# Cross attention in plain fp32: four heads at once in row and column groups, one exponential per five key tiles

**Trace summary.** The page is one execution under the profiler, slowest core; times in us unless marked ns, Lnnn a source line. Parts: engine busy times, 40 slices in busy tenths (PEclk is TensorE's granted clock), DMA queues, the critical chain, the costliest instruction groups (busy, mean ns, idle before and its releaser), DMA issues. The chain is left out here.

```text
span 2552.3 us, 48251 instructions
## 1 busy us (share of the span) xinstructions
PE 2439.3 (96%) x17768; PEld 2177.6 (85%) x17768; DVE 1766.0 (69%) x2948; ACT 1312.4 (51%) x3000; POOL 488.0 (19%) x414
## 2 busy tenths in 40 slices
PE   7999999999999999999999999999968999969998
PEld 6889999999999999999999999999956888847776
DVE  7567777777777777777777777777756555547776
ACT  3345555555555555545555555555543333346665
POOL 0311111111111111111111111111113344214443
PEclk9999999999999999999999999999968999969999
DMA  7645554555554555554555555455447989523331
GB/s 224 208 120 130 130 134 113 129 131 128 133 128 121 126 131 128 132 125 128 125 130 129 130 123 132 123 129 130 121 117 162 182 188 188 124 82 119 124 115 59
DMA packets 275409, 340.11 MB, mean 133 GB/s; under 512 B 122718, under 2 KB 182782, under 8 KB 275198
## 3 DMA queue, kind: packets, MB, share of 16 engines
q1 hardware_dynamic: 273366, 335.60, 52.3%
q10 hardware_dynamic: 1832, 1.60, 0.2%
HBM read 135.64 MB, written 59.46 MB: 76 GB/s over the span
## 5 line engine op out<-in xcount | busy, mean ns | idle before, releaser
L740 DVE TENSOR_TENSOR c_parted<-c_prob,c_parted 128x600 fp32r<-128x600 f32 x512 | 400.6, 783 | 363.6 <-ACT c_prob L686 363.6
L864 PE MATMUL c_mix<-c_parted,c_v 120*66 120x200 f32 (+1 forms) x3072 | 544.5, 270 | 0.7 <-DVE c_parted L740 0.7
L849 PEld LDWEIGHTS c_pair<-c_q_stack,c_k_stack 100*120 100x120 f32 (+1 forms) x3072 | 517.4, 186 | 11.0 <-issue 6.4
L849 PE MATMUL c_pair<-c_q_stack,c_k_stack 100*120 100x100 f32 (+1 forms) x3072 | 519.7, 227 | 6.5 <-DVE c_parted L740 5.1
L726 DVE TENSOR_REDUCE c_peak<-c_pair 100x1 f32<-100x724 f32 x512 | 456.6, 907 | 55.0 <-PE c_pair L811 39.6
L682 ACT ACTIVATE c_parted<-c_pair 128x600 fp32r<-128x600 f32 x512 | 344.4, 673 | 283.6 <-PE c_pair L849 283.4
L864 PEld LDWEIGHTS c_mix<-c_parted,c_v 120*66 120x66 f32 (+1 forms) x3072 | 418.1, 140 | 3.1 <-DVE c_parted L740 0.9
L664 ACT ACTIVATE c_v<-c_work 120x512 fp32r<-120x512 f32 (+1 forms) x192 | 115.6, 602 | 442.2 <-PE c_work L91 442.2
L686 ACT ACTIVATE c_prob<-c_pair 128x600 f32<-128x600 f32 x512 | 341.8, 667 | 0.0
L617 POOL TENSOR_TENSOR c_ct_lo<-e_stage,c_ct_hi 128x722 fp32r<-128x722 f32 x64 | 111.8, 1747 | 747.1 <-ACT c_ct_hi L650 747.1
L811 PE MATMUL c_pair<-c_k_stack,c_q_stack 96*100 96x362 f32 x1024 | 254.0, 329 | 0.0
(11 more groups left out here) (199 smaller groups left out, 5101.2 us busy)
## 6 DMA issues: line engine op xcount, KB each, us to landing
c_k_stack<-c_k_hi SPq DMA_DIRECT2D x1024, 90.2 KB, 2.1
e_stage<-in_ctx SPq DMA_DIRECT2D x32, 1444.0 KB, 6.3
c_k_stack<-c_k_lo SPq DMA_DIRECT2D x512, 90.2 KB, 2.1
c_q_stack<-q_parts SPq DMA_DIRECT2D x192, 100.0 KB, 2.4
mix_parts<-w_mixed SPq DMA_DIRECT2D x64, 200.0 KB, 3.2
p_table_space<-mix_parts SPq DMA_DIRECT2D x22, 512.0 KB, 6.1
r_x_rows<-in_x SPq DMA_DIRECT2D x25, 256.0 KB, 5.7
x<-r_x_biased SPq DMA_DIRECT2D x25, 256.0 KB, 4.3
```

Source lines behind the costliest of these rows:

```text
L740: dve.tensor_tensor(p[:, :, 1, :], prob[i % 2][:], p[:, :, 0, :], ALU.subtract).then_inc(p_lo_done, 1)
L849: return pe.matmul(pair[i % 2][0:r, t // (CT // 2), col:col + S], k_stack[:, i, c_cols(t)], q_stack[:, i, :], start=True, stop=True)
L864: return pe.matmul(mix[g % 2][0:VW, at * 2 * S:(at + 1) * 2 * S], v[0:r, t, i, :], parted[i % PR][0:r, t, :, :].rearrange("p a s -> p (a s)"),
```

**Timings so far.**

| what | value |
|---|---|
| busy, whole span | PE 2439.3 us (96%), DVE 1766.0, ACT 1312.4, POOL 488.0 |
| window 700 to 1150 us (cross attention) | PE 450.00 us, DVE 333.54, ACT 242.05, POOL 59.40; clock 1.00; DMA share 0.51 |
| window 1880 to 1960 us (end of cross, start of rows) | PE 53.75 us of 80; clock 0.69 |
| DVE subtraction for the low probabilities, L740 | 512 times, 400.6 us, 783 ns each |
| DVE peak of one head, L726, 100x724 | 512 times, 456.6 us, 907 ns each |
| ACT exponentials of a head, L682 and L686, 128x600 | 512 times each, 344.4 and 341.8 us |
| PE key matmuls, L89, from first to last of the even batches' | 111.4 to 1784.4 us |

**Reference program.**

```python
def _L0_xattn_ref(q, k, v, wq, bq, wk, bk, wv, bv, wo, bo):
    qh = (q @ wq + bq).reshape(b, -1, H, HD).transpose(0, 2, 1, 3)
    kh = (k @ wk + bk).reshape(b, -1, H, HD).transpose(0, 2, 1, 3)
    vh = (v @ wv + bv).reshape(b, -1, H, HD).transpose(0, 2, 1, 3)
    scores = jax.nn.softmax(jnp.einsum('bhqd,bhkd->bhqk', qh, kh), axis=-1)
    attn = jnp.einsum('bhqk,bhkd->bhqd', scores, vh)
    concat = attn.transpose(0, 2, 1, 3).reshape(b, -1, H * HD)
    return concat @ wo + bo
...
x = x + jnp.tanh(g_xattn[0]) * _L0_xattn_ref(_layernorm(x, axis=-1), ctx_1024, ctx_1024, L0_xattn_wq, ...)
x = x + jnp.tanh(g_ffn[0]) * _L0_ffn_ref(_layernorm(x, axis=-1), L0_ffn_g_info, L0_ffn_W_qkv, L0_ffn_W_proj, L0_ffn_b_proj)
```

**Modification.** Keys, queries and values stay fp32 and are not split or stacked. Four heads sit on the four groups of 32 partitions: their score matmuls are issued one after the other on four row groups into four banks (`quad`), the mix on four column groups of one bank. Peaks are taken for four heads and half of the keys at a time; the peak is subtracted by a two-row matmul. One ACT exponential takes five key tiles of four heads (24 tiles, five rounds a batch). POOL adds the probabilities of a group's tiles, and a matmul with ones sums them over partitions. DVE divides, adds the value bias and the finished attention is stored once; the rows stage loads it and no longer joins anything. The peaks and the scores of all rounds use the one set of four banks.

```diff
-        k_stack = m.sb("k_stack", [SROWS, H, C], F32R)
-        q_stack = m.sb("q_stack", [SROWS, H, S], F32R)
-        v = m.sb("v", [P, CT, H, VW], F32R)
-        prob = [m.sb(f"prob{i}", [P, CT, S]) for i in range(2)]
-        parted = [m.sb(f"parted{i}", [P, CT, 2, S], F32R) for i in range(PR)]
...
+CHUNK = 5
+TILES_IN_ORDER = [(g, t) for g in range(KT) for t in range(CT)]
+ROUNDS = [TILES_IN_ORDER[i:i + CHUNK] for i in range(0, KT * CT, CHUNK)]
+NR = len(ROUNDS)
+PEAKS = 2 * KT
+PROB_BUFS = 3
+VALUES_A_PEAK = len(VALUE_PARTS) // PEAKS
+KEYS_A_ROUND = (6, 6, 7, 7, 6)
+SUMS_AFTER = {3: 0, 4: 1}
...
+        keys = [m.sb(f"keys{i}", [P, KT, C]) for i in range(2)]
+        queries = [m.sb(f"queries{i}", [P, KT, S]) for i in range(2)]
+        values = [m.sb(f"values{i}", [P, CT, D]) for i in range(2)]
+        shift = m.sb("shift", [P, KT, S], F32R)
+        shift_rows = m.sb("shift_rows", [P, 2, C_FIRST], F32R)
+        prob = [m.sb(f"prob{i}", [P, HPT, CHUNK, S]) for i in range(PROB_BUFS)]
+        added = [m.sb(f"added{i}", [P, HPT, S]) for i in range(2)]
+        ones = m.sb("ones", [P, HD])
+        inverse = m.sb("inverse", [P, KT * S])
...
+        quad = m.ps("quad", [P, HPT, 512])
+        mix, sums = m.ps("mix", [P, 512]), m.ps("sums", [P, 512])
...
+            def store_attn(b):
+                sp.wait_ge(attn_done, b + 1)
+                sp.dma_start(attn_dram.rearrange("(k p) n -> p k n", p=P)[:, :, b * S:(b + 1) * S], attn[b % 2][:]
+                             ).then_inc(cross_w.attn_stored[b % 2], 16)
...
+            def add_probs(b, r):
+                pool.wait_ge(exp_done, rounds_before(b, r) + 1)
+                for g in groups_in(r):
+                    total = added[g % 2][0:C_FIRST, :, :]
+                    slots = of_group(r, g)
+                    if ROUNDS[r][slots[0]][1] == 0:
+                        if b * KT + g >= 2:
+                            pool.wait_ge(sums_full, b * KT + g - 1)
+                        first, slots = slots[0], slots[1:]
+                        left = prob[rounds_before(b, r) % PROB_BUFS][0:C_FIRST, :, first, :]
+                    else:
+                        left = total
+                    for i in slots:
+                        if left is total:
+                            pool.wait_ge(add_step, steps[0])
+                        pool.tensor_tensor(total, left, prob[rounds_before(b, r) % PROB_BUFS][0:C_FIRST, :, i, :],
+                                           ALU.add).then_inc(add_step, 1)
+                        steps[0] += 1
+                        left = total
+                pool.wait_ge(add_step, steps[0])
+                pool.sem_inc(added_done, 1)
...
+            def shift_out(b, g):
+                act.wait_ge(shift_full, b * KT + g + 1)
+                act.activation(shift[:, g, :], mix[:, g * S:(g + 1) * S], ACT.Copy, scale=-1.0).then_inc(shift_done, 1)
+            def exponentials(b, r):
+                n = rounds_before(b, r)
+                act.wait_ge(scores_full, n + 1)
+                if n >= PROB_BUFS:
+                    act.wait_ge(mix_done, n - PROB_BUFS + 1)
+                    act.wait_ge(added_done, n - PROB_BUFS + 1)
+                cols = len(ROUNDS[r]) * S
+                act.activation(prob[n % PROB_BUFS][0:C_FIRST, :, 0:len(ROUNDS[r]), :].rearrange("p j t s -> p j (t s)"),
+                               quad[0:C_FIRST, :, 0:cols], ACT.Exp).then_inc(exp_done, 1)
...
+            def keys_out(b, i):
+                n, half = divmod(i, 2)
+                cols = HALVES[half]
+                dve.wait_ge(work_full, use_of_key(b, i) + 1)
+                dve.tensor_scalar(keys[b % 2][:, n, cols], work[use_of_key(b, i) % 2][:, 0:cols.stop - cols.start],
+                                  key_bias[:, n:n + 1], None, ALU.add).then_inc(key_done, 1)
+            def find_peak(b, n):
+                g, half = divmod(n, 2)
+                dve.wait_ge(peak_full, peaks_before(b, n) + 1)
+                if half:
+                    dve.tensor_reduce(half_peak[:, half, :], quad[0:S, :, 0:PEAK_COLS], AX.X, ALU.max
+                                      ).then_inc(peak_read, 1)
+                    dve.wait_ge(peak_read, peaks_before(b, n) + 1)
+                    if b and g == 0:
+                        dve.wait_ge(shift_full, b * KT)
+                    dve.tensor_tensor(peak[:, g, 0:P:HD], half_peak[:, 0, :], half_peak[:, 1, :], ALU.max
                                       ).then_inc(peak_done, 1)
+                else:
+                    if n or b:
+                        dve.wait_ge(peak_done, b * KT + g)
+                    dve.tensor_reduce(half_peak[:, half, :], quad[0:S, :, 0:PEAK_COLS], AX.X, ALU.max
+                                      ).then_inc(peak_read, 1)
+            def finish(b):
+                dve.wait_ge(sums_full, (b + 1) * KT)
+                dve.reciprocal(inverse[:], sums[:, 0:KT * S]).then_inc(attn_step, 1)
+                dve.wait_ge(attn_step, 2 * b + 1)
+                if b >= 2:
+                    dve.wait_ge(cross_w.attn_stored[b % 2], 16 * (b // 2))
+                flat = attn[b % 2][:].rearrange("p k s -> p (k s)")
+                dve.tensor_tensor(flat, mix[:, 0:KT * S], inverse[:], ALU.mult).then_inc(attn_step, 1)
+                dve.wait_ge(attn_step, 2 * b + 2)
+                dve.tensor_tensor(attn[b % 2][:], attn[b % 2][:], repeated(cross_w.value_bias[:].unsqueeze(2), 2, S), ALU.add
+                                  ).then_inc(attn_done, 1)
...
+            def peak_scores(b, n):
+                g, half = divmod(n, 2)
+                if n == 0:
+                    pe.wait_ge(q_in[b % 2], 16 * (b // 2 + 1))
+                    if b:
+                        pe.wait_ge(exp_done, rounds_before(b, 0))
+                else:
+                    pe.wait_ge(peak_read, peaks_before(b, n))
+                if half == 0:
+                    pe.wait_ge(key_done, b * 2 * KT + 2 * g + 2)
+                for j in range(HPT):
+                    rows = slice(j * HD, (j + 1) * HD)
+                    last = pe.matmul(quad[0:S, j, 0:PEAK_COLS], queries[b % 2][rows, g, :],
+                                     keys[b % 2][rows, g, PEAK_HALVES[half]], start=True, stop=True)
+                last.then_inc(peak_full, 1)
+            def turn_peaks(b, g):
+                pe.wait_ge(peak_done, b * KT + g + 1)
+                if g:
+                    pe.wait_ge(shift_done, b * KT + g)
+                elif b:
+                    pe.wait_ge(attn_step, 2 * b)
+                pe.transpose(mix[:, g * S:(g + 1) * S], peak[:, g, :], ident[0:S, 0:S]).then_inc(shift_full, 1)
+            def scores(b, r):
+                n = rounds_before(b, r)
+                if r == 0:
+                    pe.wait_ge(peak_read, peaks_before(b, PEAKS))
+                else:
+                    pe.wait_ge(exp_done, n)
+                for g in groups_in(r):
+                    if ROUNDS[r][of_group(r, g)[0]][1] == 0:
+                        pe.wait_ge(shift_done, b * KT + g + 1)
+                for g, later, start, end in same_shift(r):
+                    for j in range(HPT):
+                        rows = slice(j * HD, j * HD + 2)
+                        pe.matmul(quad[0:C_FIRST, j, start * S:end * S], shift_rows[rows, int(later), :],
+                                  repeated(shift[rows, g, :].unsqueeze(1), 1, end - start), start=True, stop=False)
+                    for i in range(start, end):
+                        t = ROUNDS[r][i][1]
+                        for j in range(HPT):
+                            rows = slice(j * HD, (j + 1) * HD)
+                            last = pe.matmul(quad[0:c_rows(t), j, i * S:(i + 1) * S], keys[b % 2][rows, g, c_cols(t)],
+                                             queries[b % 2][rows, g, :], start=False, stop=i == end - 1)
+                last.then_inc(scores_full, 1)
+            def mix_values(b, r):
+                n = rounds_before(b, r)
+                pe.wait_ge(exp_done, n + 1)
+                if r == 0:
+                    pe.wait_ge(shift_done, (b + 1) * KT)
+                    pe.wait_ge(value_done, (b + 1) * CT)
+                for i, (g, t) in enumerate(ROUNDS[r]):
+                    for j in range(HPT):
+                        h = g * HPT + j
+                        last = pe.matmul(mix[j * HD:(j + 1) * HD, g * S:(g + 1) * S],
+                                         values[b % 2][0:c_rows(t), t, h * HD:(h + 1) * HD],
+                                         prob[n % PROB_BUFS][0:c_rows(t), j, i, :], start=t == 0, stop=t == CT - 1)
+                last.then_inc(mix_done, 1)
+            def sum_probs(b, g):
+                pe.wait_ge(added_done, rounds_before(b, FINISHED_IN[g]) + 1)
+                if g == 0 and b:
+                    pe.wait_ge(attn_step, 2 * b - 1)
+                for j in range(HPT):
```

(211 more changed lines are left out.)

505 lines of the change are left out of this document (117 added, 388 removed).

**Effect.** The edit cost 3.7% of the run time.

The changed kernel takes 2653.82 us (median of 4 runs, 2652.1 to 2657.01) against 2558.81 us for the kernel before on the same chip: ratio 1.0374, 95% interval 1.0352 to 1.0396. It is 95 us slower. The prediction was 2467 us with a range of 2400 to 2535.

A forecast was written before the change was run, and what follows sets the result against it. TensorE's issue pitch was taken to bound cross attention: 2.7 us saved less 0.8 charged gives 1.9 us a batch, 60 us over 31 batches, plus perhaps 30 at the ends: 2467 us, range 2400 to 2535.

The forecast's parts named there:

- 0.8 us a batch: Cross attention, TensorE: charge for the three closing DVE operations after the fourth peak and the transposes waiting for ACT.
- what the new matmuls save: Cross attention, TensorE: attention matmuls fall from 21.4 to 18.7 us, saving 2.7 us a batch; key and value products stay.
- The 5.6 for the peaks: Cross attention, TensorE: estimate of 5.6 us a batch for eight peaks of 361 columns.
- the prediction's own price: Some 0.22 us per 100 columns of four heads at full clock, taken from self-attention's grouped fp32 matmuls.
- The self-attention rows that gave the prediction its prices: Self-attention's plain fp32 grouped matmuls: eight over two row groups took 0.90 us, the column-grouped mix, sixteen in 0.94 us.
- The reduction of a half peak: Cross attention, DVE: twice the elements of the earlier 907 ns reduction, about 1.7 us with handshakes added.
- the additions on POOL: Cross attention: POOL gains 20 additions of about 1 us, all under TensorE.
- The rival of the prediction: Cross attention: 8 peaks and 5 rounds each wait 0.5 us, 3.8 us more a batch, near 2645 us; slower given 0.10.
- The ends: Last batch, hand-over at 1880 to 1960 us and the disappearing joining: perhaps 30 us saved.
- 1.9 less: Cross attention: net saving of 1.9 us a batch, 60 us over 31 batches.

**Why the prediction was wrong.**

**The main cause of the longer time: three closing operations of DVE in one piece between two peaks.** The scores of the peaks share one set of four banks, so the next peak's matmuls start only when DVE has reduced the last ones. Once a batch, after the fourth peak, DVE takes the reciprocal of the sums, multiplies and adds the bias: 2.65, 0.57 and 1.03 us. TensorE runs out of value products and waits 2.15 us, and after some of these waits it runs at a lower clock, which costs a third of the batches another 1.5 us. With the reciprocal alone left out the kernel took 2570.06 us instead of 2653.82; with all the work kept, but the reciprocal cut in five and the three operations spread over the batch, 2569.02 us. That is 84 to 85 of the 95 us by which the change is slower.

**The step that failed first.** The prediction saw this place and charged "0.8 us a batch" for the closing operations together with the transposes, which wait for ACT. The closing operations cost 2.74 us with their effect on the clock (58.59 less 55.85 us a batch), and the transposes' wait another 0.43: 3.2 us in place of 0.8. The prediction priced none of the three operations by itself, and the reciprocal alone is over three times the whole charge. The trace of the kernel before had it, with the same 400 elements in each partition:

```profile
L744 DVE RECIPROCAL w_sums<-w_sums x1: 2640/2640/2640, 1869.9 to 1869.9; 112x400 f32<-112x400 f32 x1
```

The Trainium skill, in "VectorE: DVE Perf Modes", section "First, the fixed hardware budget", states that the reciprocal runs as an iterative division with a repeat count of 8. The trace agrees in kind, though it does not show the repeats: 2.65 us against 0.57 us for a multiplication of as many elements.

**The second, and the larger in us: what the new matmuls save.** The prediction had 21.4 us of attention matmuls a batch fall to 18.7, and the key and value products stay as they were. With the waits spread away, the attention matmuls measured 20.35 us: 5.46 for the score tiles (predicted 5.2), 4.60 for the mix (5.2), 6.37 for the peaks (5.6), 2.16 for the shifts (1.8), 1.19 for the sums (0.9), and 0.57 for transposes, not counted. The 5.6 for the peaks does not follow from the prediction's own price: 0.22 us per 100 columns is 0.79 us for a peak of 361 columns and 6.35 us for eight, nearly what was measured. The key and value products rose from 33.37 to 35.07 us. So 1.1 us is saved on one side and 1.7 us lost on the other, 0.6 us lost where 2.7 were to be saved, and TensorE, without its long wait, is slower than before: 55.85 us a batch against 54.86. Against the kernel before, the wait is nearly the whole loss; against the forecast, this missing saving weighs more, 3.3 us a batch or some 100 us in 31 batches. With the closing operations spread the kernel still took 2569 us, 102 us more than forecast.

The key and value products lose their time at the edges of the grouped blocks, where the array changes between groups of rows or columns and the whole. A batch has 13 such blocks among these products, 8 of peaks and 5 of rounds. One of them in the changed kernel, a peak among value products, is below: the last product ahead of it takes 0.32 us to the next start and the first behind it 0.33, where the others take 0.23 to 0.24.

```profile
1010.54 0.40 PE L90 MATMUL c_work<-w_wv_lo,c_ct_hi 128*120 128x512 f32 x1
1010.78 0.39 PE L91 MATMUL c_work<-w_wv_hi,c_ct_lo 128*120 128x512 f32 x1
1011.10 0.87 PE L753 MATMUL c_quad<-c_keys,c_queries 32*100 32x361 f32 x8
1011.90 0.50 PE L89 MATMUL c_work<-w_wv_hi,c_ct_hi 128*120 128x512 f32 x1
1012.23 0.40 PE L90 MATMUL c_work<-w_wv_lo,c_ct_hi 128*120 128x512 f32 x1
1012.47 0.39 PE L91 MATMUL c_work<-w_wv_hi,c_ct_lo 128*120 128x512 f32 x1
```

For key products the two steps are 0.25 and 0.27 us, where the others take 0.17 (medians over eight batches). Added up, what the products next to other matmuls take beyond the usual step is 2.45 us a batch with the closing operations spread, and was 0.74 in the kernel before: the difference, 1.7 us, is the whole rise. Not all of it must come from the groups: behind the transposes, which use the whole array, the first value product takes 0.31 us as well. Two runs bear on the groups themselves. One matmul on a group of rows, put into a stream of key products, cost 0.32 us more than one of the same columns on all rows, in fp32r as in fp32. Five more interruptions by blocks of the mix a batch, with the same matmuls, made the kernel 59 us slower: 0.25 us each where the clock held, some 37 us in all, and the rest went with more falls of the clock.

The self-attention rows that gave the prediction its prices are of the grouped matmuls alone. The trace of the kernel before has the edges too, just ahead of the mix from which a price was taken: a full product takes 0.23 us to the next start ahead of transposes on the whole array (2405.93 to 2406.16), but 0.33 ahead of a block on column groups (2407.68 to 2408.01).

```profile
2405.70 0.39 PE L90 MATMUL s_out_bank<-s_w_lo,s_ot_hi 128*100 128x512 f32 x1
2405.93 0.39 PE L91 MATMUL s_out_bank<-s_w_hi,s_ot_lo 128*100 128x512 f32 x1
2406.16 0.53 PE L1782 MATMUL s_turned<-e_ident,s_prob 106*100 106x106 f32 x4
...
2407.45 0.39 PE L90 MATMUL s_out_bank<-s_w_lo,s_ot_hi 128*100 128x512 f32 x1
2407.68 0.40 PE L91 MATMUL s_out_bank<-s_w_hi,s_ot_lo 128*100 128x512 f32 x1
2408.01 0.94 PE L1794 MATMUL s_out_bank<-s_pt,s_values 100*32 100x106 f32 x32
```

The Trainium skill has the rule in "TensorEngine Tiling (Array Packing)", section "Key Properties": changing the tiling mode, not just the tile, drains TensorE. The runs agree in that the change costs time, some 0.3 us for going and coming back.

**What was right.** Four row groups and four column groups do run together: 24 tiles of four heads took 5.5 us for the scores and 4.6 for the mix, against 5.2 forecast for each. The reduction of a half peak took 1.66 us (1.7 forecast), the additions on POOL 1.04 us (1), and DVE and ACT were relieved as said, which brought no time since TensorE set the pace. Seven of eight peaks cause no wait.

**The rival of the prediction** was that every one of the 8 peaks and 5 rounds waits 0.5 us for the single set of banks, for a time near 2645 us. That is close to what was measured, but the time is a coincidence: the trace has one long wait a batch for the peaks, none at the rounds.

**The ends** (the last batch, the hand-over to the rows stage and the joining that disappears) were to give 30 us. In the two traced executions everything outside the 31 steps from batch to batch gave 9. This was only worked out from the traces; no run tried it.

**The misses together.** By the traces a batch takes 3.7 us more where 1.9 less was forecast. Of these 5.6 us the matmuls are 3.3 and the waits with the clock 2.4 (both rounded). Over the batches that is some 170 us, and the ends add some 20, against the 193 us between the forecast gain of 90 and the loss of 103 in the traced executions; between the medians the loss is 95.

**What to carry to other kernels.**

Where several users share one set of banks, read the longest piece of work that the engine emptying the banks does between two of them, operation by operation, and not its busy share: DVE was 40% busy and held TensorE for 2 us. Price a reciprocal from a row of its own. When small matmuls go to row or column groups, count the blocks as well as the matmuls, and read the step of the full-array product next to such a block: each block among full-array products cost about 0.2 to 0.3 us here, and in all more than the grouped matmuls saved (1.7 against 1.1 us a batch).

**What the runs showed of the hardware that was not expected.**

A wait of 2.15 us was enough to bring the clock down, though not each time. In the changed kernel 10 of 30 batches had a stretch at a granted clock of about half, the lower of TensorE's two levels (1.2 in place of 2.4 GHz), where a value matmul lasted 0.63 us instead of 0.39. Each of these stretches began within 1.7 us of the end of such a wait. With the long wait gone none did, at a clock of 1.00 from 120 to 1885 us, though the interruptions by grouped matmuls were as many. With the wait kept and five more interruptions in a batch 21 of 30 batches were slow, at 1.5 us each. Why the fall comes in some batches and not in others the runs do not settle, nor whether more of them fell because of the interruptions or because each batch had become 1.2 us longer.

The price of a small matmul in a stream of full-array ones depends more on its group of rows than on its type: a group of 2 or 32 rows added 0.32 us to the price on all 128 rows, and plain fp32 added 0.11 us to that of fp32r, all with 100 columns.
